# A selective-scan kernel: decays kept in SBUF, paired spreads of dt*x, softplus's rounding term on ScalarE

## The chip, the cores and the metric

The kernel runs on one core of a Trainium2 chip. The metric is the device time of one execution in microseconds; lower is better. Five engines work side by side, each through its own queue in program order, tied together by semaphores: TensorE (PE in the profile), VectorE (DVE), ScalarE (ACT), GpSimd (POOL) and SyncE (SP), which here issues the DMAs.

## What is computed

The input is x, 16 x 96 x 64 x 64 in float32. After a group norm comes a gated block with a Mamba layer of 192 channels over the 4096 pixels of each image, then a frequency-domain mixing layer and a feed-forward layer with 8-bit rounding. The part that matters here is the Mamba layer, cut to its core:

```python
dt = jax.nn.softplus(jnp.einsum('blr,dr->bld', dt_r, dt_w) + dt_b)
A = -jnp.exp(A_log)
def step(h, inp):
    dt_t, x_t, B_t, C_t = inp
    da = jnp.exp(dt_t[..., None] * A)
    h = da * h + (dt_t * x_t)[..., None] * B_t[:, None, :]
    y = jnp.einsum('bdn,bn->bd', h, C_t)
    return (h, y)
```

There are 16 states for each of the 192 channels of each image, so 16 x 192 x 16 recurrences of length 4096.

## The kernel before

The stages run one after another: group norm, the scan stage, two spectrum stages and the output stage. Only the scan stage (`scan_stage`) is touched.

It works in 64 runs (RUNS). A run is a pair of images and one eighth of their pixels, 512 positions (TC). The 2 x 192 channels of the pair lie in three tiles of 128 partitions, and each run walks 24 steps s (UN), eight for a tile. A step scans 16 channels with all 16 states, as two scans j of 128 partitions x 512 columns. What a step needs:

- the decay exp(dt*A): SyncE spreads dt from memory over the states into dtb, and ScalarE's `decay` makes two Exp passes of it (line 600), scaled by a_neg;
- the input dt*x, spread over the states. In three steps of four TensorE does it with a selection matrix (two matmul calls, each two passes, into ps_x[:, s % 2] in PSUM), and VectorE multiplies it by B in place (line 745). In every fourth step (`by_pool(s)`, s % 4 == 3, a "pool step" below) SyncE loads dt*x spread from memory into dxb in SBUF, and GpSimd multiplies it by B;
- the scan, on VectorE (line 753), from the decay, the input and the kept state hst, into one of four buffers h;
- the product of h with C, on GpSimd, into p (one operation of 128 x 1024), which TensorE sums over the states into ps_y (every second step, four groups of two matmul passes).

The decays of the 18 other steps lie in SBUF, in three buffers `da` taken in turn by `before(s)`; those of the pool steps go into PSUM, into ps_x[:, 1], which has no spread in such a step. Hence the waits. TensorE's spread for step s waits until scan s-2 is done. ScalarE's decay for a pool step is issued in its own step s and waits for scan s-2; the other decays are issued one step ahead, in step s-1, and wait for scan s-4. GpSimd's and VectorE's order of work in a step stands written out in the bodies below.

Around the steps of run r, the same engines prepare run r+1 (`pre`: projections, convolutions, silu, softplus), begin run r+2 (`conv`) and finish run r-1 (`post`); each piece is hung on a step number. The names that the change touches:

- softplus(v) is relu(v) + log(1 + e) with e = exp(-|v|). ScalarE makes |v| (ab), relu(v) (dt_), e in place of ab (step 9) and log(1 + e) (lg, step 11). The rounding term is e - ((1 + e) - 1): VectorE makes (1 + e) - 1 into xh in step 10 (line 773, step name "m"), GpSimd subtracts it from ab, adds the result to lg and that to dt_ (steps "e", "l", "d", spread over GpSimd's steps 10 to 23).
- VectorE then multiplies dt_ by xs into dtx (line 779, steps 17 and 22, and step 1 of the next run), which feeds both TensorE's spreads and SyncE's stores to dx_rows.
- xh is otherwise the input of the short convolution, with its last two columns kept.
- `Steps` is a list of names counted up on one semaphore: AC for ScalarE's preparation, DV for VectorE's, PO for GpSimd's.
- `keep_states` in ScalarE's step s copies the last column of scan s-3, after a wait for that scan.

## Time and profile before

| | us |
|---|---|
| median of 3 runs | 8970.54 (8944.15 to 8987.23) |
| profiled execution | 8934.85, its span 8932.9, mean granted clock 0.956 |
| busy in the span, TensorE | 8134.2 (91%) |
| VectorE | 7607.8 (85%) |
| GpSimd | 6440.9 (72%) |
| ScalarE | 6009.5 (67%) |
| DMA, share of 16 engines, queue 1 | 67.9% |

The page divides the span into 40 slices. The scan stage takes the slices 2 to 30, in which TensorE and VectorE stand at 9 tenths and GpSimd at 8; then GpSimd falls to 3 tenths. A busy time counts from an instruction's start to its end, with whatever it waits for in between inside the engine; idle time ahead of a group is put down to the engine whose semaphore came last. A line number can be that of a helper: 414 is every matmul of the scan stage, 789 every operation of GpSimd in it, 605 every silu. A group is named by output and inputs, so `h<-ps_x,hst,dxb` is the scan of a pool step, its decay in ps_x, and `h<-da,hst,ps_x` the scan of another step.

### The profile page before, as it was taken

The numbers are of one execution on the slowest core, as the hardware profiler recorded it, in microseconds if no ns is written. First come the engines' busy times: TensorE is split into PE (matmuls) and PEld (weight loads), VectorE is DVE, ScalarE is ACT, GpSimd is POOL, SyncE is SP. The second block draws the span as 40 slices with busy tenths as digits, with TensorE's granted clock in tenths as the row PEclk, the third lists the DMA queues.
The fourth block names the chain that finished last, engine by engine and source line by source line (L and its number), as shares of the span: only waits on it lengthen the run. The fifth ranks groups of instructions, "written<-read, shape, count | busy, mean of one in ns | idle before, by whom it ended". The sixth has DMA issues, their size and how long they took to land. (4 is left out here: it accounts for less than half of the span.)

```text
span 8932.9 us, 122160 instructions
## 1 busy us (share of the span) xinstructions
PE 8134.2 (91%) x30116; PEld 2887.5 (32%) x30116; DVE 7607.8 (85%) x9313; ACT 6009.5 (67%) x10074; POOL 6440.9 (72%) x3744
## 2 busy tenths in 40 slices
PE   2999999999999999999999999999969979979998
PEld 1222222222222222222222222222215545545554
DVE  4889899999999999999988999999867757758888
ACT  2777777777777777777776777767736645546666
POOL 0788888888888888888888888888865523333333
PEclk9999999999999999999999999999969989989999
DMA  6777777777777777777776777777758865556553
GB/s 146 186 187 190 191 198 192 196 196 197 200 189 201 200 192 193 199 198 192 195 197 185 200 193 198 197 194 197 192 143 194 187 183 148 148 129 142 121 126 92
DMA packets 869415, 1609.36 MB, mean 180 GB/s; under 512 B 81857, under 2 KB 247617, under 8 KB 858370
## 3 DMA queue, kind: packets, MB, share of 16 engines
q1 hardware_dynamic: 862594, 1530.05, 67.9%
q10 hardware_dynamic: 4608, 50.33, 1.3%
q0 software_dynamic: 1792, 25.17, 0.7%
q14 instruction: 377, 3.09, 0.1%
q8 instruction: 44, 0.72, 0.0%
HBM read 1345.18 MB, written 260.05 MB: 180 GB/s over the span
## 5 line engine op out<-in xcount | busy, mean ns | idle before, releaser
L789 POOL TENSOR_TENSOR p<-h,c_t 128x1024 f32<-128x1024 f32 x1536 | 3645.0, 2376 | 714.4 <-DVE h L753 693.4
L753 DVE TENSOR_TENSOR_SCAN h<-da,hst,ps_x 128x512 f32<-128x512 f32 x2304 | 2813.2, 1263 | 0.0
L745 DVE TENSOR_TENSOR ps_x<-ps_x,b_t 128x512 f32<-128x512 f32 x2304 | 1483.3, 689 | 458.6 <-PE ps_x L414 445.8
L414 PE MATMUL ps_pp<-xin,taps 96*128 96x512 f32 (+1 forms) x4608 | 1699.0, 608 | 29.0 <-ACT xin L702 29.0
L414 PE MATMUL ps_x<-dtx,xsel 32*128 32x512 f32 x4608 | 1407.0, 664 | 201.2 <-DVE h L753 201.2
L600 ACT ACTIVATE da<-dtb,a_neg 128x512 f32<-128x512 f32 x2304 | 1526.2, 711 | 69.6 <-issue 50.7
L789 POOL TENSOR_TENSOR dxb<-dxb,b_t 128x512 f32<-128x512 f32 x768 | 1019.5, 1327 | 152.3 <-DMA dxb<-dx_rows 151.7
L753 DVE TENSOR_TENSOR_SCAN h<-ps_x,hst,dxb 128x512 f32<-128x512 f32 x768 | 939.8, 1265 | 105.3 <-ACT ps_x L600 101.1
L414 PEld LDWEIGHTS ps_pp<-xin,taps 96*128 96x128 f32 (+1 forms) x4608 | 565.8, 162 | 1127.7 <-issue 1033.3
L414 PE MATMUL ps_pp<-xa,wm 128*128 128x512 f32 (+3 forms) x2048 | 752.9, 701 | 169.8 <-ACT zs L605 147.8
L414 PE MATMUL ps_y<-p,ysel 128*32 128x512 f32 x6144 | 864.1, 636 | 6.0 <-POOL p L789 6.0
L600 ACT ACTIVATE ps_x<-dtb,a_neg 128x512 f32<-128x512 f32 x768 | 497.6, 681 | 480.9 <-DVE h L753 480.1
L605 ACT ACT_TABLE_LOAD x449 | 576.1, 1283 | 259.9 <-POOL zs L789 247.6
L414 PEld LDWEIGHTS ps_x<-dtx,xsel 32*128 32x128 f32 x4608 | 379.2, 189 | 1107.7 <-DVE h L753 662.0
L1271 POOL TENSOR_TENSOR b_u<-b_u,b_coef 128x384 f32<-128x384 f32 x264 | 263.7, 999 | 480.5 <-DVE b_u L1247 480.5
L713 ACT ACT_TABLE_LOAD x449 | 576.1, 1283 | 8.2
L1415 POOL TENSOR_TENSOR b_out<-b_t,b_o 96x512 f32<-96x512 f32 x128 | 179.0, 1401 | 520.8 <-DVE b_o L1567 354.3
L958 POOL TENSOR_TENSOR b_sum<-b_xt,b_dl 96x512 f32<-96x512 f32 x128 | 286.2, 2237 | 248.2 <-PE b_ps_c L1051 213.9
L590 ACT ACTIVATE hst<-h,keepcol 128x2 f32<-128x2 f32 x1533 | 432.9, 286 | 7.3 <-DVE h L753 5.1
L414 PEld LDWEIGHTS ps_pp<-xa,wm 128*128 128x128 f32 (+3 forms) x2048 | 197.0, 175 | 714.5 <-issue 382.0
L639 ACT ACTIVATE xh<-ps_pp 128x512 f32<-128x512 f32 x192 | 107.7, 596 | 435.7 <-PE ps_pp L414 435.7
L1185 ACT ACTIVATE b_q<-b_q 128x384 f32<-128x384 f32 x264 | 138.0, 523 | 372.0 <-DVE b_q L1256 372.0
(155 smaller groups left out, 12409.8 us busy)
## 6 DMA issues: line engine op xcount, KB each, us to landing
dtb<-dt_rows SPq DMA_DIRECT2D x3072, 256.0 KB, 5.2
dxb<-dx_rows SPq DMA_DIRECT2D x768, 256.0 KB, 4.7
dt_rows<-dt SPq DMA_DIRECT2D x192, 256.0 KB, 3.6
dx_rows<-dtx SPq DMA_DIRECT2D x192, 256.0 KB, 5.1
b_xt<-in_x SPq DMA_DIRECT2D x32, 1536.0 KB, 13.2
b_dl<-delta_chunks SPq DMA_DIRECT2D x32, 1536.0 KB, 17.8
spectrum<-b_fa SPq DMA_DIRECT2D x128, 384.0 KB, 6.1
b_at<-spectrum SPq DMA_DIRECT2D x64, 768.0 KB, 8.8
```

The lines of the kernel that those rows point to most:

```text
L414: return nc.tensor.matmul(out, lhsT, rhs, start=start, stop=stop)
L590: nc.scalar.mul(hst[:, 2 * sv:2 * sv + 2], h[:, sv % NH, :, TC - 1], keepcol[:, 1 - pv, :])\
L600: ins = nc.scalar.activation(at, dtb[:, sv % NDT, j, :], ACT.Exp, scale=a_neg[:, 2 * sv + j:2 * sv + j + 1])
L605: return nc.scalar.activation(out, in_, ACT.Silu, bias=bias)
L713: nc.scalar.preload_act_table_set("natural_log_exp_and_others")
L745: nc.vector.tensor_tensor(bu[:, j, :], bu[:, j, :], b_t[:, par, b, :], ALU.mult)\
L753: ins = nc.vector.tensor_tensor_scan(h[:, s % NH, j, :], decay[:, j, :], bu[:, j, :], hst[:, 2 * s + j:2 * s + j + 1], ALU.mult, ALU.add)
L789: return nc.gpsimd.tensor_tensor(out, a, b, op)
L958: nc.gpsimd.tensor_tensor(ts[:, k % 2, :].rearrange("c (a n) -> c a n", a=NJ), tokens, change, ALU.add)\
L1185: nc.scalar.activation(Q[:, m, :], Q[:, m, :], ACT.Relu)
L1271: nc.gpsimd.tensor_tensor(U[:, m, :], U[:, m, :], c3, ALU.add).then_inc(biased, 1)
L1415: nc.gpsimd.tensor_tensor(of_chunk(ot[:, :], k % NCH), by_n2(t1[:, k % 8, :]), by_n2(o16[:, k % 2, :]), ALU.add).then_inc(finished, 1)
```

## The change

The decays of all steps go to `da` in SBUF, in three buffers taken by s % 3, always issued one step ahead with a wait for scan s-3. ps_x then holds spreads only, and TensorE issues those of steps 4k and 4k+1 together in step 4k, that of 4k+2 in its own step. VectorE's line 773 goes; ScalarE makes 1 + e and then 1 - (1 + e) by two Identity passes over 128 x 1536 in step 11 ahead of the Ln, and GpSimd adds the result where it subtracted.

```diff
--- before.py
+++ after.py
@@ -284,10 +284,10 @@
         T = range(3)
         PE = Steps(sem("pe_pre"), "xm0 xm1 xm2 c0 c1 c2 xp dt0 dt1 dt2 z0 z1 z2 g0 g1 g2")
         AC = Steps(sem("act_pre"), "hist xm0 xm1 xm2 xs0 xs1 xs2 xp ab0 re0 ab1 re1 ab2 re2 "
-                                   "ex ln zs0 zs1 zs2 gs0 gs1 gs2")
+                                   "ex one back ln zs0 zs1 zs2 gs0 gs1 gs2")
         PC = Steps(sem("pe_conv"), "cv0 cv1 cv2")
         AX = Steps(sem("act_conv"), "xa0 xa1 xa2")
-        DV = Steps(sem("dve_pre"), "keep m")
+        DV = Steps(sem("dve_pre"), "keep")
         DX = Steps(sem("dve_dtx"), "x0 x1 x2")
         PO = Steps(sem("pool_pre"), "e0 e1 l0 d0 e2 l1 d1 l2 d2")
         PEQ = Steps(sem("pe_post"), "mo0 mo1 mo2 op0 op1")
@@ -464,14 +464,15 @@
                             tile, m = s // 8, s % 8
                             if s % 8 == 0:
                                 wait_step(pe, DX, r, f"x{tile}")
-                            if not by_pool(s):
+                            if s % 2 == 0:
 
                                 wait(pe, h_ready, U - 1)
-                                for j in range(2):
-                                    row = 32 * (2 * (m % 2) + j)
-                                    ins = mm(ps_x[:, s % 2, j, :], xsel[row:row + 32, m // 2, :],
-                                             dtx[row:row + 32, tile, :], True, True)
-                                ins.then_inc(x_ready, 1)
+                                for v in (s, s + 1) if s % 4 == 0 else (s,):
+                                    for j in range(2):
+                                        row = 32 * (2 * (v % 2) + j)
+                                        ins = mm(ps_x[:, v % 2, j, :], xsel[row:row + 32, m // 2, :],
+                                                 dtx[row:row + 32, tile, :], True, True)
+                                    ins.then_inc(x_ready, 1)
                         if s % 2 == 1 and ((S and s >= 5) or (post and s < 5)):
 
                             late = s < 5
@@ -594,10 +595,9 @@
 
                     wait(act, dt_in[sv % NDT], (i * (UN // NDT) + sv // NDT) * 32 + 32)
 
-                    wait(act, h_ready, i * UN + sv - (1 if by_pool(sv) else NDA))
+                    wait(act, h_ready, i * UN + sv - (NDA - 1))
                     for j in range(2):
-                        at = ps_x[:, sv % 2, j, :] if by_pool(sv) else da[:, before(sv) % NDA, j, :]
-                        ins = nc.scalar.activation(at, dtb[:, sv % NDT, j, :], ACT.Exp,
+                        ins = nc.scalar.activation(da[:, sv % NDA, j, :], dtb[:, sv % NDT, j, :], ACT.Exp,
                                                    scale=a_neg[:, 2 * sv + j:2 * sv + j + 1])
                     ins.then_inc(da_ready, 1)
 
@@ -608,9 +608,7 @@
                     i1, q, nx = r + 1, r - 1, 1 - par
                     for s in range(UN):
                         U = r * UN + s
-                        if S and by_pool(s):
-                            decay(r, s)
-                        if S and s + 1 < UN and not by_pool(s + 1):
+                        if S and s + 1 < UN:
                             decay(r, s + 1)
                         if pre and s + 1 == UN:
                             decay(i1, 0)
@@ -678,8 +676,12 @@
                                 nc.scalar.activation(ab[:, :, :], ab[:, :, :], ACT.Exp, scale=-1.0).then_inc(AC.sem, 1)
                             if s == 11:
 
+                                wait_step(act, AC, i1, "ex")
+                                nc.scalar.activation(xh[:, :, 0:TC], ab[:, :, :], ACT.Identity, bias=1.0).then_inc(AC.sem, 1)
+                                wait_step(act, AC, i1, "one")
+                                nc.scalar.activation(xh[:, :, 0:TC], xh[:, :, 0:TC], ACT.Identity, bias=1.0, scale=-1.0)\
+                                  .then_inc(AC.sem, 1)
                                 wait_step(act, PO, i1 - 1, "d2")
-                                wait_step(act, AC, i1, "ex")
                                 nc.scalar.activation(lg[:, :, :], ab[:, :, :], ACT.Ln, bias=1.0).then_inc(AC.sem, 1)
                             if s in ZG_AT:
                                 for n in ZG_AT[s]:
@@ -735,11 +737,12 @@
                             b = tile if tile < 2 else s % 2
                             done = r * UD + before(s)
                             px, slot = ps_x[:, s % 2, :, :], s // 4 % NDX
+                            decay = da[:, s % NDA, :, :]
                             if by_pool(s):
-                                decay, bu = px, dxb[:, slot, :, :]
+                                bu = dxb[:, slot, :, :]
                                 wait(dve, u_pool, 2 * (r * UP + (s // 4 + 1)))
                             else:
-                                decay, bu = da[:, before(s) % NDA, :, :], px
+                                bu = px
                                 wait(dve, x_ready, done + 1)
                             for j in range(0 if by_pool(s) else 2):
                                 nc.vector.tensor_tensor(bu[:, j, :], bu[:, j, :], b_t[:, par, b, :], ALU.mult)\
@@ -767,11 +770,6 @@
                                 wait_step(dve, PEQ, q, f"mo{n}")
                                 nc.vector.tensor_tensor(gs[:, nx, n, :], (bank_b, ps_y[:, nx, :], bank_b)[n], gs[:, nx, n, :],
                                                         ALU.mult).then_inc(DVQ.sem, 1)
-                        if pre:
-                            if s == 10:
-                                wait_step(dve, AC, i1, "ex")
-                                nc.vector.tensor_scalar(xh[:, :, 0:TC], ab[:, :, :], 1.0, 1.0, ALU.add, ALU.subtract)\
-                                  .then_inc(DV.sem, 1)
                         for tile, at, mine, i, pv in ((0, 17, pre, i1, nx), (1, 22, pre, i1, nx), (2, 1, S, r, par)):
                             if s == at and mine:
                                 wait_step(dve, PO, i, f"d{tile}")
@@ -818,9 +816,9 @@
                                     .then_inc(yz_ready, 1)
                         if pre:
                             for tile in {10: (0,), 14: (1,), 18: (2,)}.get(s, ()):
-                                wait_step(pool, DV, i1, "m")
+                                wait_step(pool, AC, i1, "back")
                                 wait_step(pool, AC, i1, "ln")
-                                tt(ab[:, tile, :], ab[:, tile, :], xh[:, tile, 0:TC], ALU.subtract).then_inc(PO.sem, 1)
+                                tt(ab[:, tile, :], ab[:, tile, :], xh[:, tile, 0:TC], ALU.add).then_inc(PO.sem, 1)
                             for tile in {14: (0,), 18: (1,), 22: (2,)}.get(s, ()):
                                 wait_step(pool, PO, i1, f"e{tile}")
                                 tt(lg[:, tile, :], lg[:, tile, :], ab[:, tile, :], ALU.add).then_inc(PO.sem, 1)
```

## Rows read from the trace of the kernel before

**Rows 1.** Busy time by engine, 600 to 6200 us; first row names the columns

```profile
core 0: us, PE busy (x) PEld busy (x) DVE busy (x) ACT busy (x) POOL busy (x), PEclk, DMA share, GB/s
600.00:6200.00 5600.00, 5279.02 (x19008) 1508.67 (x19002) 5100.27 (x5397) 4080.37 (x6692) 4857.15 (x2700) 0.97 0.75 195
```

**Rows 2.** Groups by line, VectorE, 600 to 6200 us; columns as in part 5

```profile
L753 DVE TENSOR_TENSOR_SCAN h<-da,hst,ps_x 128x512 f32<-128x512 f32 x2023 | 2470.1, 1263 | 0.0
L745 DVE TENSOR_TENSOR ps_x<-ps_x,b_t 128x512 f32<-128x512 f32 x2024 | 1303.3, 689 | 386.1 <-PE ps_x L414 374.6
L753 DVE TENSOR_TENSOR_SCAN h<-ps_x,hst,dxb 128x512 f32<-128x512 f32 x676 | 827.3, 1265 | 95.0 <-ACT ps_x L600 95.0
L779 DVE TENSOR_TENSOR dtx<-dt,xs 128x512 f32<-128x512 f32 x169 | 327.8, 1939 | 0.0
...
L773 DVE TENSOR_SCALAR xh<-ab 128x1536 f32<-128x1536 f32 x56 | 96.8, 1728 | 0.0
```

**Rows 3.** Records of lines 779 and 753: minimum/median/maximum ns

```profile
L779 DVE TENSOR_TENSOR dtx<-dt,xs x192: 655/1696/5469, 210.6 to 6519.8; 128x512 f32<-128x512 f32 x192
...
L753 DVE TENSOR_TENSOR_SCAN h<-da,hst,ps_x x2023: 1243/1261/1278, 599.6 to 6193.9; 128x512 f32<-128x512 f32 x184
L753 DVE TENSOR_TENSOR_SCAN h<-ps_x,hst,dxb x676: 1250/1260/1285, 601.0 to 6196.3; 128x512 f32<-128x512 f32 x169
```

**Rows 4.** Timeline, 3218 to 3225 us; columns: start, duration, engine, line

```profile
3218.05 4.68 POOL L789 TENSOR_TENSOR p<-h,c_t 128x1024 f32<-128x1024 f32 x2
...
3219.42 5.08 DVE L779 TENSOR_TENSOR dtx<-dt,xs 128x512 f32<-128x512 f32 x1
...
3222.69 1.26 POOL L789 TENSOR_TENSOR lg<-lg,ab 128x512 f32<-128x512 f32 x1
```

**Rows 5.** Timeline, 3526 to 3531 us, the same place three runs later

```profile
3525.80 5.11 POOL L789 TENSOR_TENSOR p<-h,c_t 128x1024 f32<-128x1024 f32 x2
...
3526.80 1.91 DVE L779 TENSOR_TENSOR dtx<-dt,xs 128x512 f32<-128x512 f32 x1
```

**Rows 6.** Timeline, 3198 to 3203 us, line 779 for another tile

```profile
3199.92 0.67 DVE L779 TENSOR_TENSOR dtx<-dt,xs 128x512 f32<-128x512 f32 x1
3200.00 1.71 POOL L789 TENSOR_TENSOR dxb<-dxb,b_t 128x512 f32<-128x512 f32 x1
```

**Rows 7.** Timeline of VectorE, 3281 to 3302 us: steps 13, 16 and 17

```profile
3283.16 1.30 DVE L745 TENSOR_TENSOR ps_x<-ps_x,b_t 128x512 f32<-128x512 f32 x2 [1.72 <-PE ps_x L414]
...
3294.88 1.30 DVE L745 TENSOR_TENSOR ps_x<-ps_x,b_t 128x512 f32<-128x512 f32 x2 [1.86 <-PE ps_x L414]
...
3298.71 1.30 DVE L745 TENSOR_TENSOR ps_x<-ps_x,b_t 128x512 f32<-128x512 f32 x2 [0.18 <-PE ps_x L414]
```

**Rows 8.** Timeline of ScalarE, 3252 to 3282 us: xin, then steps 9 to 12

```profile
3252.91 2.83 ACT L702 ACTIVATE xin<-xin,coefcol 96x64 f32<-96x64 f32 x6
3255.66 1.28 ACT L600 ACTIVATE ps_x<-dtb,a_neg 128x512 f32<-128x512 f32 x2
...
3269.68 1.48 ACT L678 ACTIVATE ab<-ab 128x1536 f32<-128x1536 f32 x1
...
3273.88 1.47 ACT L683 ACTIVATE lg<-ab 128x1536 f32<-128x1536 f32 x1
...
3279.06 1.33 ACT L600 ACTIVATE da<-dtb,a_neg 128x512 f32<-128x512 f32 x2
```

**Rows 9.** Timeline, 3273 to 3282 us, TensorE and GpSimd

```profile
3275.70 1.27 POOL L789 TENSOR_TENSOR ab<-ab,xh 128x512 f32<-128x512 f32 x1
...
3277.31 3.35 PE L414 MATMUL ps_pp<-xa,wm 128*64 128x512 f32 x8 [2.37 <-ACT zs L605]
```

**Rows 10.** Groups by line, GpSimd, 600 to 6200 us

```profile
L789 POOL TENSOR_TENSOR p<-h,c_t 128x1024 f32<-128x1024 f32 x1349 | 3201.4, 2376 | 615.9 <-DVE h L753 599.0 <-PE ps_y L414 16.3
L789 POOL TENSOR_TENSOR dxb<-dxb,b_t 128x512 f32<-128x512 f32 x674 | 895.5, 1329 | 127.3 <-DMA dxb<-dx_rows 126.7
```

**Rows 11.** Records of line 984, in the stage behind the scan

```profile
L984 DVE TENSOR_TENSOR b_tp<-b_tn,b_lv x128: 672/682/2432, 6666.9 to 7169.9; 96x512 f32<-96x512 f32 x128
```

## The prediction

> **What bounds the kernel now.** I read the engine row of the page first, then the busy time of the stretch from 600 to 6200 us. It holds the scan's steady state: 56 executions of VectorE's line 773, which runs once a run, so a run is 5600 / 56 = 100.0 us. In a run TensorE is busy 5279 / 56 = 94.3 us, VectorE 91.1, GpSimd 86.7 and ScalarE 72.9, at a granted clock of 0.97 [rows 1]. No engine is saturated. They form a ring: TensorE spreads dt*x, VectorE multiplies and scans, GpSimd multiplies the states by C, TensorE sums. VectorE has the fewest idle microseconds of the engines that carry the ring step by step, so I then read its groups and what ended its idle time [rows 2]. Per run it waits 374.6 / 56 = 6.7 us for spreads of TensorE ahead of line 745, and 95.0 / 56 = 1.7 us for decays ahead of the scans of the pool steps (s % 4 == 3). The clean-up stages behind 6600 us are not touched by the change, and I give them no difference.
>
> The last thing to see is a duration and not a wait. Line 779, a tensor_tensor whose inputs dt_ and xs are both in SBUF, takes between 655 and 5469 ns for the same 512 columns. The scans, of either form, stay between 1243 and 1285 ns in 2699 records [rows 3]. Both forms now have one input in SBUF and one in PSUM.
> Three short timelines say why line 779 swings. At 3219.42 it starts 1.37 us into a GpSimd operation and ends at 3224.50, right behind the third of three operations that GpSimd runs back to back (the last ends at 3223.95) [rows 4]. At 3526.80 the same order of work gives 1.91 us: VectorE got in at the first boundary, and this time it is GpSimd's pair of products that takes 5.11 us and not 4.68 [rows 5]. At 3199.92 VectorE is there first and takes 0.67, and GpSimd's dxb takes 1.71 us where an operation of the same shape takes 1.27 [rows 6, 9]. So an operation of VectorE with two SBUF inputs and one of GpSimd exclude each other here; the later one waits for the end, and VectorE does not always get the next boundary.
>
> **What the change does, part by part (per run, then times 64 runs).**
> 1. VectorE's rounding step, line 773, goes: 96.8 us in 56 = 1.73 us [rows 2]. It sits in VectorE's own order between two scans: -1.73.
> 2. Decays of pool steps go to da instead of the PSUM slot ps_x[1]. Today ScalarE can only start them when scan s-2 is done, and the product of step s-2 must be out of that slot; VectorE waits 1.70 us a run for it [rows 2]. Afterwards decay s+1 is issued in ScalarE's step s, as for the others, with three buffers in turn (it waits for scan s-2, a step earlier relative to its use than now). The wait should go: -1.70, bounds 0 and -1.70. The other decays lose a quarter of their lead (scan sv-3 in place of sv-4); the two exponentials take 1.33 us [rows 8] and a step of VectorE two products and two scans, 2 x 689 + 2 x 1263 ns = 3.9 us [rows 2], so I take nothing for it, and up to 1.7 us if that lead is missed once a run.
> 3. Spreads for steps 4k and 4k+1 are issued together. There are as many matmuls as before; only those for 4k+1 move ahead of TensorE's other work of step 4k, and they need not wait for the pool step's scan any more. At step 13 of one run VectorE waits 1.72 us for such a spread and at step 17 0.18; at step 16, a 4k step, 1.86, which the pairing does not touch [rows 7]. The even share of six in eighteen is 2.2 us a run. Bounds 0 and -2.2; I take -1.5, near the upper one, as the two rows of one run give 1.9. TensorE's later work in step 4k (sums, projections) is behind 1.1 us more of spreads, and gets it back in step 4k+1.
> 4. ScalarE gets two Identity passes over 128x1536 in step 11, ahead of the Ln. The nearest rows are the Exp (1.48 us) and the Ln (1.47 us) over the same shape: 2 x 1.48 = 2.95 us a run. No table load comes with them: the Identity passes over xin are followed by an Exp with no load between [rows 8]. Behind them in ScalarE's queue stand the Ln, a table load, the two silus of zs and then the decays 13 and 14. Who waits: TensorE, which already stands 2.37 us for zs before it can go on to the third product and the gates, and GpSimd's first correction (ab) in step 10, which starts 0.35 us after the Ln ends and so would stand too [rows 8, 9]. Spread 13 is now ahead of that stop, spread 14 behind it, and GpSimd's 2.6 us stand is in part time in which it leaves the scans alone. Bounds 0 and +2.95; I take the middle, +1.5.
> 5. GpSimd's subtraction becomes an addition of the same shape: nothing.
> 6. The scans of pool steps now read da and dxb, both in SBUF. There are 12 a run, 827.3 / 56 = 14.8 us of VectorE [rows 2]. No row of before shows a scan with two SBUF inputs. The nearest row is line 779, and I take it: two streams from SBUF are what the three timelines have in common, and GpSimd is busy 87% of a run. Its mean is 1939 ns against 0.66 undisturbed [rows 2, 3], a wait of 1.28 us; that is my price for the first scan of each pair. The second comes directly behind the first, when GpSimd has its product p of the step before waiting; it waits nothing if VectorE keeps its turn, or one whole p (2.33 us, half of the 4.68) if not [rows 4]; half of it is 1.17. So 6 x (1.28 + 1.17) = +14.7. Bounds: below, nothing at all if scans don't exclude GpSimd; above, 4.42 + 2.33 a pair if every pair meets the case of rows 4, that is +40 us.
> 7. VectorE now arrives later at each step after a pool step, so TensorE has its spreads ready more often: of the 6.7 - 1.5 = 5.2 us of waits for TensorE that are left, half is taken as covered: -2.6 (bounds 0 and -5.2).
>
> The Trainium skill bears on term 6. Its page "SBUF — State Buffer", section "Who interferes with whom", says that a VectorE instruction with two SBUF inputs contends with a GpSimd instruction that reads SBUF, while one with at most one SBUF input does not, and that the second to issue blocks fully. The trace agrees with the first two, by line 779's 655 to 5469 ns and the scans' 1243 to 1285; that the second to come is served at the next boundary it shows only sometimes (1.91 us), and 5.08 us speaks against it.
>
> Sum: -1.73 - 1.70 - 1.5 + 1.5 + 14.7 - 2.6 = +8.7 us a run, times 64 = +555 us. The profiled execution took 8934.85 us (span 8932.9), so 9490 by its own time; it lies 36 us under the median of the three runs, 8970.5, and so 9525 against that median. One cross-check: GpSimd's 86.7 us and the 14.8 us of excluded scans make 101.5, inside a run of 108.7, so the sum is possible.
>
> **The rivals.**
> - *The scans get in at no price, and GpSimd alone sets the pace.* Then a run can't be under 101.5 us, 1.5 more than now: +96 us, about 9065. For it: at the third place of line 779 (0.67 us, rows 6) VectorE lost nothing, and a scan follows directly on another, so it may hold its turn. Against it: GpSimd stands 599 us of the stretch, 10.7 a run, for VectorE's scans [rows 10], and those waits can't all vanish. Chance 0.14.
> - *Every second scan lets a product in between, or VectorE starves as in rows 4.* With 1.28 and 2.33 for every pair the waits are 21.7 us, the run is 115.7, and the time 8970 + 64 x 15.7 = 9975; from there up to 10500 if some of the first scans miss boundaries as well. For it: GpSimd ran three operations in a row past a waiting VectorE. Against it: GpSimd gets few steps ahead of its input. Chance 0.17.
> - *Scans don't exclude GpSimd* (only plain two-input operations do, or the scan's pace leaves room). It decides at once: if the pool scans stay at 1.26 us, then terms 6 and 7 fall out and what is left is -1.73 - 1.70 - 1.5 + 1.5 = -3.4 us a run, -220 us: 8750, faster. With term 4 in full and terms 2 and 3 at nothing it would be +1.2 us a run, +80. For it: no row of before shows a scan with such inputs. Against it: line 779, and in the next stage line 984, a two-input operation too, which goes from 672 to 2432 ns [rows 11]. Chance 0.12, with 0.10 of it faster by over 0.5%.
> - *The forecast*: 0.57.
>
> **How the numbers follow.** The likeliest case gives 9525. The range leaves out the 0.12 of scans without exclusion and the upper half of the starving case: 9040 (just under GpSimd's floor) to 10000. Faster by over 0.5% (45 us, about what a measurement of this kernel can tell): 0.10. Within it: 0.02. Slower: 0.88, as all cases with exclusion start at +96.
>
> **What would show it.** In the profile after, the group of scans over da and dxb has a mean well above 1.26 us (1.26 + 1.2 = 2.5 by my price) with a wide spread, and GpSimd's p and dxb have means above 2376 and 1329 ns; the scans with ps_x stay at 1.26. Waits of VectorE for decays of pool steps are gone, waits for spreads at 4k+1 too, and line 773's group is missing. ScalarE has 128 more passes of about 1.48 us, and TensorE's wait for zs in step 12 is up to 3 us longer. The prediction is wrong if the scans over da and dxb have the old duration, or if their lengthening is eaten by waits that VectorE had anyway.

## The result and the profile after

The changed kernel takes 9369.12 us (median of 4 runs, 9361.62 to 9371.31), the kernel before 8964.14 us in the median of the four runs it has beside it. The ratio is 1.0449, with a 95% interval from 1.0422 to 1.0476: 405 us slower. The profiled execution took 9361.62 us, its span is 9359.7, its mean granted clock 0.917 (0.956 before).

The same steady state, from 600 to 6500 us, is the counterpart of [rows 1]. GpSimd issues 24 products p in a run and has 1335 in the stretch, so a run is 5900 / 55.6 = 106.1 us, 6.1 more than before.

```profile
600.00:6500.00 5900.00, 5183.24 (x18802) 1435.90 (x18803) 5517.86 (x5282) 4214.79 (x6728) 5193.20 (x2673) 0.91 0.69 183
```

Per run VectorE is busy 99.2 us (91.1 before), GpSimd 93.4 (86.7), ScalarE 75.8 (72.9), TensorE 93.2 (94.3).

VectorE's groups, the counterpart of [rows 2]:

```profile
L756 DVE TENSOR_TENSOR_SCAN h<-da,hst,ps_x 128x512 f32<-128x512 f32 x2003 | 2444.0, 1261 | 53.9 <-ACT hst L591 53.9
L756 DVE TENSOR_TENSOR_SCAN h<-da,hst,dxb 128x512 f32<-128x512 f32 x666 | 1468.3, 2245 | 0.0
L748 DVE TENSOR_TENSOR ps_x<-ps_x,b_t 128x512 f32<-128x512 f32 x2002 | 1281.1, 684 | 249.8 <-PE ps_x L414 249.8
L777 DVE TENSOR_TENSOR dtx<-dt,xs 128x512 f32<-128x512 f32 x168 | 296.2, 1763 | 0.0
...
L771 DVE TENSOR_TENSOR gs<-ps_pp,gs 128x512 f32<-128x512 f32 x110 | 74.5, 677 | 78.4 <-PE ps_y L414 40.9 <-PE ps_pp L414 37.5
```

The scans of the pool steps went from 1265 to 2245 ns in the mean; the others stayed at 1261. That is 0.98 us in each of 12 scans, 11.8 us a run. Their waits for a decay (1.7 us a run) are gone, the rounding step is gone, and the waits for TensorE's spreads fell from 6.7 to 249.8 / 55.6 = 4.5 us a run. New is 1.0 us for ScalarE's copy of the last state (hst), which frees the buffer of h that the scan writes; the wait ahead of the products of the run before (gs) is 1.4 us and was 16.2 / 59 = 0.3.

One pool step of the changed kernel, in the timeline from 3246 us and, to part the pair, from 3247.1 us (start, duration, engine, line):

```profile
3245.78 4.49 DVE L756 TENSOR_TENSOR_SCAN h<-da,hst,dxb 128x512 f32<-128x512 f32 x2
...
3246.02 3.17 POOL L787 TENSOR_TENSOR p<-h,c_t 128x1024 f32<-128x1024 f32 x1 [2.00 <-DVE h L756]
...
3246.95 3.32 DVE L756 TENSOR_TENSOR_SCAN h<-da,hst,dxb 128x512 f32<-128x512 f32 x1
```

The first scan begins at 3245.78 and takes its usual time. GpSimd's product of the step before starts 0.24 us later, should take 2.35 and takes 3.17. The second scan, from 3246.95, needs 3.32 us: it lasts until GpSimd's product is through (3249.19), and then 1.08 more. Taken one by one over 61 runs, 262 of 366 first scans took under 1.3 us, and 244 of 366 second scans over 3. The steps decide which. In steps 3, 11, 15 and 19 GpSimd is not in an operation when the first scan starts: in all 61 runs that scan keeps its 1.26 us and the second takes 3.31, 4 x 61 = 244 of each. In steps 7 and 23 GpSimd is mostly in a product already, so the first scan pays (2.7 and 3.4 us, medians); behind it the second takes 1.25 us in step 7 and 2.22 in step 23, behind a shorter operation (lg). GpSimd pays as well (counterpart of [rows 10]):

```profile
L787 POOL TENSOR_TENSOR p<-h,c_t 128x1024 f32<-128x1024 f32 x1335 | 3341.0, 2506 | 594.3 <-DVE h L756 444.2 <-PE ps_y L414 150.1
L787 POOL TENSOR_TENSOR dxb<-dxb,b_t 128x512 f32<-128x512 f32 x668 | 899.8, 1347 | 0.0
L787 POOL TENSOR_TENSOR ab<-ab,xh 128x512 f32<-128x512 f32 x168 | 306.0, 1821 | 114.6 <-ACT lg L685 114.6
```

The mean of p went from 2376 to 2506 ns, and that of the corrections ab from 1206 to 1821. The first of them now also waits for the Ln.

ScalarE's new passes and TensorE around its stand for zs, with the granted clock before and after (counterparts of [rows 8] and [rows 9]):

```profile
L680 ACT ACTIVATE xh<-ab 128x1536 f32<-128x1536 f32 x55 | 82.2, 1494 | 0.0
...
L682 ACT ACTIVATE xh<-xh 128x1536 f32<-128x1536 f32 x55 | 81.6, 1483 | 1.8
```

```profile
3351.33 1.14 PE L414 MATMUL ps_x<-dtx,xsel 32*128 32x512 f32 x8
3357.73 3.88 PE L414 MATMUL ps_pp<-xa,wm 128*64 128x512 f32 x8 [5.26 <-ACT zs L605]
3361.54 1.93 PE L414 MATMUL ps_pp<-xin,wgate 96*128 96x512 f32 x2
```

Each pass takes about 1.49 us. TensorE stands 5.26 us for zs where it stood 2.37, and the third product behind it takes 3.88 us, not 3.35. The granted clock fits that:

```profile
core 0: us, PE busy (x) PEld busy (x) DVE busy (x) ACT busy (x) POOL busy (x), PEclk, DMA share, GB/s
3357.70:3361.60 3.90, 3.87 (x9) 0.65 (x9) 2.94 (x5) 3.87 (x7) 3.90 (x3) 0.50 1.03 237
3366.50:3371.00 4.50, 4.50 (x20) 1.41 (x18) 4.38 (x5) 4.44 (x7) 1.79 (x2) 1.00 0.51 114
```

Right behind the longer stand the product runs at 0.50, TensorE's lower level of 1.2 GHz; in the kernel before the same product, behind 2.37 us, had 0.59, part of it at the upper level and part at the lower:

```profile
3277.30:3280.60 3.30, 3.29 (x9) 0.50 (x9) 3.30 (x5) 3.27 (x6) 3.28 (x2) 0.59 1.05 238
```

### The profile page after: what moved, and what is told of

It reads as the page before. It is cut to its first block and busy times, and to the rows that moved or that the text cites. A ratio compares the mean times of both kernels' runs of the same rounds, so it can differ in the third digit from the quotient of the medians.

```text
span 9359.7 us, 121441 instructions
## 1 busy us (share of the span) xinstructions
PE 8048.5 (86%) x30116; PEld 2813.8 (30%) x30116; DVE 8150.9 (87%) x9249; ACT 6218.2 (66%) x10202; POOL 6886.2 (74%) x3744
## 5 line engine op out<-in xcount | busy, mean ns | idle before, releaser
L787 POOL TENSOR_TENSOR p<-h,c_t 128x1024 f32<-128x1024 f32 x1536 | 3847.4, 2508 | 692.3 <-DVE h L756 533.1
L600 ACT ACTIVATE da<-dtb,a_neg 128x512 f32<-128x512 f32 x3072 | 2047.2, 715 | 1211.5 <-DVE h L756 1199.1
L414 PE MATMUL ps_pp<-xin,taps 96*128 96x512 f32 (+1 forms) x4608 | 1814.2, 655 | 28.9 <-ACT xin L704 28.4
L756 DVE TENSOR_TENSOR_SCAN h<-da,hst,dxb 128x512 f32<-128x512 f32 x768 | 1697.2, 2250 | 0.0
L414 PE MATMUL ps_x<-dtx,xsel 32*128 32x512 f32 x4608 | 940.4, 674 | 352.3 <-DVE h L756 352.3
L414 PE MATMUL ps_pp<-xa,wm 128*128 128x512 f32 (+3 forms) x2048 | 840.8, 810 | 394.7 <-ACT zs L605 331.2
L787 POOL TENSOR_TENSOR ab<-ab,xh 128x512 f32<-128x512 f32 x192 | 348.7, 1817 | 331.4 <-ACT lg L685 331.4
L414 PEld LDWEIGHTS ps_x<-dtx,xsel 32*128 32x128 f32 x4608 | 246.1, 189 | 981.4 <-DVE h L756 581.9
L414 PE MATMUL ps_pp<-zs,wmo 128*64 128x512 f32 (+3 forms) x768 | 311.4, 671 | 120.1 <-ACT xs L605 117.1
L777 DVE TENSOR_TENSOR dtx<-dt,xs 128x512 f32<-128x512 f32 x192 | 335.9, 1750 | 65.4 <-POOL dt L787 65.4
```

Of the source, the lines that this page charges most:

```text
L414: return nc.tensor.matmul(out, lhsT, rhs, start=start, stop=stop)
L600: ins = nc.scalar.activation(da[:, sv % NDA, j, :], dtb[:, sv % NDT, j, :], ACT.Exp, scale=a_neg[:, 2 * sv + j:2 * sv + j + 1])
L756: ins = nc.vector.tensor_tensor_scan(h[:, s % NH, j, :], decay[:, j, :], bu[:, j, :], hst[:, 2 * s + j:2 * s + j + 1], ALU.mult, ALU.add)
L777: nc.vector.tensor_tensor(dtx[:, tile, :], dt_[:, tile, :], xs[:, pv, tile, :], ALU.mult).then_inc(DX.sem, 1)
L787: return nc.gpsimd.tensor_tensor(out, a, b, op)
```

## The experiments

All ratios are against runs of the kernel before on the same chip. A difference in microseconds is the ratio's part over one times 9000, the level of the kernel before in these runs (8984.7 to 8999.9). Waits and groups come from one profiled execution of each kernel. That of the kernel before took 8934.85 us and so lies 50 to 65 us under that level, 0.8 to 1.0 us a run: where the other profile lies near the median of its own kernel, a difference of profiles comes out larger by about that much than the difference of the times.

**One part alone: the rounding term on ScalarE (e1).** From the kernel before:

```diff
+                                wait_step(act, AC, i1, "ex")
+                                nc.scalar.activation(xh[:, :, 0:TC], ab[:, :, :], ACT.Identity, bias=1.0).then_inc(AC.sem, 1)
+                                wait_step(act, AC, i1, "one")
+                                nc.scalar.activation(xh[:, :, 0:TC], xh[:, :, 0:TC], ACT.Identity, bias=1.0, scale=-1.0)\
+                                  .then_inc(AC.sem, 1)
...
-                                wait_step(dve, AC, i1, "ex")
-                                nc.vector.tensor_scalar(xh[:, :, 0:TC], ab[:, :, :], 1.0, 1.0, ALU.add, ALU.subtract)\
-                                  .then_inc(DV.sem, 1)
```

> The kernel before with only the rounding term moved to ScalarE (two Identity passes ahead of the Ln in step 11). Theory (the loss is the exclusion between GpSimd and the two-input scans): little, since VectorE loses 1.73 us a run and ScalarE's 2.95 us arrive only in part, so between -60 and +150 us against the kernel before, the pool scans stay at 1.26 us. Rival (the loss is ScalarE's new work, which holds up zs, TensorE's third product and so the spread of step 14): +250 us or more, most of the measured 405.

Measured: 9344.25 us, ratio 1.0377 (1.0351 to 1.0403), +339 us. The pool scans stay at 1260 ns, so nothing of this is the exclusion. The rival was right about this part. VectorE, ScalarE and TensorE at steps 11 to 13 of one run of e1, timelines of each engine:

```profile
3354.25 1.48 ACT L678 ACTIVATE ab<-ab 128x1536 f32<-128x1536 f32 x1
...
3358.44 1.47 ACT L682 ACTIVATE xh<-ab 128x1536 f32<-128x1536 f32 x1
3359.95 1.48 ACT L684 ACTIVATE xh<-xh 128x1536 f32<-128x1536 f32 x1
3361.34 1.47 ACT L687 ACTIVATE lg<-ab 128x1536 f32<-128x1536 f32 x1
...
3364.12 1.08 ACT L605 ACTIVATE zs<-ps_pp 128x512 f32<-128x512 f32 x2
```

```profile
3364.77 3.88 PE L414 MATMUL ps_pp<-xa,wm 128*64 128x512 f32 x8 [5.26 <-ACT zs L605]
...
3369.90 1.13 PE L414 MATMUL ps_x<-dtx,xsel 32*128 32x512 f32 x4
```

```profile
3371.07 1.30 DVE L749 TENSOR_TENSOR ps_x<-ps_x,b_t 128x512 f32<-128x512 f32 x2 [6.73 <-PE ps_x L414]
```

ScalarE has no gap between 3354.25 and the zs passes. TensorE's product starts 5.26 us late, its spread of step 13 stands behind it in its order, and VectorE waits 6.73 us for that spread where it waited 1.72 [rows 7]. The 5.0 more are 2.89 of longer stand, 1.65 by which VectorE arrives earlier without its rounding step (in the same place before, the rounding step starts at 3273.14 and the scan behind it at 3274.79), and about half a microsecond of the slower product. VectorE's groups of e1 from 600 to 6500 us, 55.7 runs:

```profile
L749 DVE TENSOR_TENSOR ps_x<-ps_x,b_t 128x512 f32<-128x512 f32 x2004 | 1289.4, 688 | 855.8 <-PE ps_x L414 847.7
L757 DVE TENSOR_TENSOR_SCAN h<-ps_x,hst,dxb 128x512 f32<-128x512 f32 x668 | 815.0, 1260 | 39.9 <-ACT ps_x L600 39.9
L778 DVE TENSOR_TENSOR dtx<-dt,xs 128x512 f32<-128x512 f32 x167 | 364.6, 2183 | 0.0
```

Waits for spreads are 15.2 us a run and were 6.7: 6.0 of the 8.5 more are at step 13 and 1.5 at step 16. Three dtx cost 0.7 more, waits for decays are down from 1.7 to 0.7, and the rounding step's 1.7 are gone. Together that is +6.5 by the profiles; the times say +5.3.

**One part alone: the decays (e2), and the decays with the paired spreads (e3).** e2 is the kernel before with

```diff
-                    wait(act, h_ready, i * UN + sv - (1 if by_pool(sv) else NDA))
+                    wait(act, h_ready, i * UN + sv - (NDA - 1))
...
-                        at = ps_x[:, sv % 2, j, :] if by_pool(sv) else da[:, before(sv) % NDA, j, :]
-                        ins = nc.scalar.activation(at, dtb[:, sv % NDT, j, :], ACT.Exp,
+                        ins = nc.scalar.activation(da[:, sv % NDA, j, :], dtb[:, sv % NDT, j, :], ACT.Exp,
```

and with the two places that go with it (the decay issued one step ahead in every step, and the scan reading da in every step) as in the diff ahead; e3 adds the paired spreads.

> The kernel before with all decays in SBUF, spreads issued one by one as before, VectorE's rounding step kept. Theory: this alone makes the scans over da and dxb wait, the second of each pair near 2.8 us on average as in the changed kernel and the first near 1.7, so +10 to +12 us of scans a run, less 1.7 for the decay wait and some of TensorE's waits: +350 to +550 us against the kernel before. Rival (ScalarE's new work is the loss): under +150 us, though the scans are longer, because VectorE had idle time to give.

> As e2, with the spreads of steps 4k and 4k+1 issued together; the difference to e2 is the pairing alone, the difference to the changed kernel is the rounding term alone. Theory: pairing gives 1.5 us a run, so 50 to 100 us under e2. Rival: VectorE now waits inside its scans and TensorE has its spreads ready in any case, so the pairing is worth under 30 us. If ScalarE's new work costs its middle price, the changed kernel stands within 100 us of this one.

Measured: e2 9298.05 us, ratio 1.0328 (1.0303 to 1.0353), +295; e3 9141.21 us, ratio 1.0162 (1.0137 to 1.0187), +146. e2 came under its expected band. Groups of VectorE from 600 to 6500 us, of e2 and then of e3:

```profile
L751 DVE TENSOR_TENSOR_SCAN h<-da,hst,dxb 128x512 f32<-128x512 f32 x670 | 1475.4, 2241 | 0.0
L743 DVE TENSOR_TENSOR ps_x<-ps_x,b_t 128x512 f32<-128x512 f32 x2010 | 1287.7, 684 | 236.1 <-PE ps_x L414 221.9
```

```profile
L752 DVE TENSOR_TENSOR_SCAN h<-da,hst,dxb 128x512 f32<-128x512 f32 x689 | 1524.1, 2250 | 0.0
L744 DVE TENSOR_TENSOR ps_x<-ps_x,b_t 128x512 f32<-128x512 f32 x2068 | 1317.0, 680 | 55.1 <-PE ps_x L414 55.1
```

The scans wait alike (2241 and 2250 ns), so the exclusion is there with the decays alone and the pairing doesn't touch it. The pairing gives 149 us, more than was expected: VectorE's waits for spreads go from 221.9 to 55.1 us in the stretch. Against e3, the changed kernel has only the rounding term more: 1.0449 - 1.0162 is 258 us, where under 100 had been expected. So, in this order, two thirds of the loss came with the rounding term and a third with decays and pairs together.

**What the second scan waits for (e5, e4).** In e5 GpSimd's product of step 4k+2 waits for the next scan too:

```diff
-                            wait(pool, h_ready, U + 1)
+                            wait(pool, h_ready, U + (2 if s % 4 == 2 else 1))
```

> The changed kernel, but GpSimd's product of steps 4k+2 waits until scan 4k+3 is done as well, so that GpSimd has nothing to start between the two scans of a pool step. Theory (the second scan waits for exactly that product): the second scans fall from a mean of 2.78 us to under 1.7, and the time moves little or falls by up to 200 us, since GpSimd gives up about 2.4 us a pool step instead. Rival (two input streams from SBUF are slow by themselves, by the memory or by other engines): the second scans keep their 2.78 us and the time rises.

Measured: 9559.56 us, ratio 1.062 (1.0594 to 1.0645), 154 us over the changed kernel. The records of line 756 in e5 (minimum/median/maximum ns):

```profile
L756 DVE TENSOR_TENSOR_SCAN h<-da,hst,dxb x768: 1246/1256/3343, 256.1 to 7200.8; 128x512 f32<-128x512 f32 x192
```

The median of the pool scans is 1256 ns, and of 732 of them 639 are under 1.3 us, among them all 366 second scans: with the product out of the way, two streams from SBUF cost nothing. The rival that they are slow by themselves is refuted. The 93 longer ones are first scans, 92 of them in steps 3 and 23 and begun while GpSimd was in its product of the step before last. The time was mis-expected: it was to fall or hardly move. GpSimd's late products are paid for behind it, above all at step 7, where VectorE waits 4.3 us a run for TensorE's ps_y.

In the first e4 kernel the product takes half the columns, and in the second it is two fills:

```diff
-                            tt(p[:, s % NPR, :, :], h[:, s % NH, :, :],
-                               c_t[:, par, b:b + 1, :].to_broadcast([128, 2, TC]), ALU.mult).then_inc(p_ready, 1)
+                            tt(p[:, s % NPR, :, 0:TC // 2], h[:, s % NH, :, 0:TC // 2],
+                               c_t[:, par, b:b + 1, 0:TC // 2].to_broadcast([128, 2, TC // 2]), ALU.mult).then_inc(p_ready, 1)
```

```diff
+                            stand_apart(pool, passed)
+                            nc.gpsimd.memset(p[:, s % NPR, 0, :], 0.0)
+                            nc.gpsimd.memset(p[:, s % NPR, 1, :], 0.0).then_inc(p_ready, 1)
```

> The changed kernel with GpSimd's product p over half the columns (2 x 256 of 2 x 512; the other half of y's sum is left out). Exclusion by whole instructions: the second scan of a pool step waits for one product, so its mean extra time falls from 1.5 us to about half, and what was 3.31 us at its upper quarter becomes about 2.2 (1.26 + 2.05 - 1.15). Rival (two SBUF streams slow each other whatever GpSimd does): 2.78 us mean and 3.31 at the upper quarter stay.

> The changed kernel with the product p replaced by two fills of the same buffer (memsets of 512 columns each; the product with C is left out), so GpSimd writes and doesn't read there. If only GpSimd's reads exclude a scan with two SBUF inputs, the first and second scans of steps 3, 11, 15 and 19 all take 1.26 us, and only dxb, ab, lg, dt and zs can still hold one up. If any GpSimd operation does, second scans still lose about the length of a fill, 0.5 to 1 us.

Scans and GpSimd's groups, first with half products, then with fills:

```profile
L757 DVE TENSOR_TENSOR_SCAN h<-da,hst,dxb 128x512 f32<-128x512 f32 x725 | 1245.2, 1757 | 0.0
```

```profile
L788 POOL TENSOR_TENSOR p<-h,c_t 128x512 f32<-128x512 f32 x1450 | 2101.5, 1449 | 1654.4 <-DVE h L757 1198.2 <-PE ps_y L415 447.9 <-ACT gs L606 4.5
```

```profile
L756 DVE TENSOR_TENSOR_SCAN h<-da,hst,dxb 128x512 f32<-128x512 f32 x724 | 940.7, 1340 | 0.0
```

```profile
L808 POOL MEMSET p<- 128x512 f32 x1446 | 757.0, 524 | 2139.4 <-DVE h L756 1567.9 <-PE ps_y L414 571.4
```

With half products the second scans of steps 3, 11, 15 and 19 go from 3.31 to 2.22 us, and the first ones of step 23 from 3.37 to 2.29, by the 1.1 us that the product is shorter; the second ones of step 23, behind lg, stay at 2.23. With fills nearly all scans take 1.26 us; the 61 longer ones that are left in 61 runs, 2.23 us, all in step 23, began behind an lg, an operation that reads. The two fills together take 2 x 0.52 us, not much less than an undisturbed half product (1.27), and hold nothing up. So a two-input scan is excluded by GpSimd's reads, not by its writes. The single executions took 8865.1 and 8706.5 us; both kernels compute only part of y or nothing of it and leave GpSimd less to do, so the times price nothing.

**Why the rounding term costs so much (e10, e6, e7, e13, e12).** e10 takes VectorE's rounding step out of the kernel before and puts nothing in its place.

> The kernel before with VectorE's rounding step (line 773) taken out and nothing in its place; GpSimd's operation is kept but subtracts ab from itself, so the rounding term is left out. It prices the 1.73 us a run that the change takes from VectorE. If they lie on the path, -110 us. If VectorE only arrives earlier at step 13, where TensorE stands behind ScalarE's zs (as e1's 6.73 us suggest: 1.72 + 2.9 + 1.7), nothing to -50 us, and VectorE's wait at step 13 grows from 1.1 us a run to about 2.5.

Measured: ratio 1.0019 (0.9993 to 1.0045). The 1.73 us a run are worth nothing that can be told from noise; VectorE's waits for spreads, 393.2 us from 600 to 6500 before, are 612.9:

```profile
L745 DVE TENSOR_TENSOR ps_x<-ps_x,b_t 128x512 f32<-128x512 f32 x2102 | 1351.9, 688 | 621.6 <-PE ps_x L414 612.9
```

That is 3.8 us a run more, about twice what was taken away: this profiled execution took 9032.7 us, 98 more than that of the kernel before, though the times differ by 0.2%. Most of it, 2.4 us, is at step 13.

e6 puts ScalarE's two passes into step 12 of the changed kernel, behind the Ln and the first two zs, and GpSimd's first correction into step 13; e7 does the same to e1.

```diff
+                            if s == 12:
+                                wait_step(act, AC, i1, "ex")
+                                nc.scalar.activation(xh[:, :, 0:TC], ab[:, :, :], ACT.Identity, bias=1.0).then_inc(AC.sem, 1)
...
-                            for tile in {10: (0,), 14: (1,), 18: (2,)}.get(s, ()):
+                            for tile in {13: (0,), 14: (1,), 18: (2,)}.get(s, ()):
```

> The changed kernel with ScalarE's two Identity passes behind the Ln and the silus of zs (step 12 in place of 11) and GpSimd's first correction three steps later; the same work, another place. Theory as the runs now stand (the passes cost by holding up zs and, through TensorE's third product, VectorE's steps 13 to 16; the longer stand also halves TensorE's clock for that product): TensorE's wait for zs falls from 5.26 to about 2.4 us, and 150 to 280 us come back, to 9110 to 9250. Rival (ScalarE or GpSimd is short of time as such): under 60 us come back.

> The kernel before with the rounding term on ScalarE in step 12, behind Ln and zs. As e6 moved TensorE's stand from the third product (5.26 back to 2.4 us) to the first convolution taps, which wait for the third zs (2.2 us a run), and gave back about 90 us, this should give back 100 to 200 of e1's 340: +140 to +240 us against the kernel before. Rival (only the place ahead of zs costs): within 60 us of the kernel before.

Measured: e6 ratio 1.0343 (1.0313 to 1.0373), 95 us under the changed kernel, less than expected; e7 ratio 1.0147 (1.0115 to 1.018), 207 us under e1 and 132 over the kernel before, a little better than expected. TensorE's groups of e6 that wait for zs:

```profile
L414 PE MATMUL ps_pp<-xin,taps 96*128 96x512 f32 x2052 | 1069.7, 661 | 126.7 <-ACT zs L605 126.7
...
L414 PE MATMUL ps_pp<-xa,wm 128*64 128x512 f32 x452 | 190.9, 938 | 134.9 <-ACT zs L605 134.9
```

The stand ahead of the product is 134.9 us in the stretch, 2.4 a run, as before the change; but the convolution taps now stand 2.2 us a run for the third zs. In e7 they do so for 0.8 us a run, and instead decays of pool steps come late, 224.2 us in the stretch and 97.9 in the kernel before, mostly that of step 15. So the place counts, and neither of the two places is free.

e12 issues the spread of step 13 in step 12 of the kernel before, ahead of the wait for zs, and no longer in step 13; e13 does the same to e1.

```diff
                             if s == 12:
+                                if S:
+                                    wait(pe, h_ready, U)
+                                    for j in range(2):
+                                        row = 32 * (2 + j)
+                                        ins = mm(ps_x[:, 1, j, :], xsel[row:row + 32, 2, :],
+                                                 dtx[row:row + 32, 1, :], True, True)
+                                    ins.then_inc(x_ready, 1)
                                 wait_step(pe, AC, i1, "zs0")
```

> The kernel before with one change in TensorE's order: the spread of step 13 is issued in step 12 ahead of the wait for zs, in time in which TensorE stands 2.37 us. VectorE's wait at step 13 (1.1 us a run on average) goes; step 14 may take part of it over. -20 to -70 us against the kernel before.

> e1 (only the rounding term on ScalarE) with the spread of step 13 issued ahead of the wait for zs, as in e12. If the loss of e1 comes in through TensorE's order (7.0 us a run of waits at step 13), a good part comes back: 100 to 250 us under e1, with a wait of 2 to 3 us left at step 14, as in the changed kernel. If ScalarE's time as such is the limit, under 40 us.

Measured: e13 9223.7 us, ratio 1.0256 (1.0223 to 1.0289), 109 us under e1: a third of e1's loss comes in by TensorE's order at step 13. Taking the spread out of the chain doesn't free VectorE from it. In e13 the scan of step 13 waits for ScalarE directly, for the copy hst, which stands in ScalarE's order behind the same passes and zs, 155.9 us in the stretch or 2.7 a run, and step 14 waits 2.5 us a run for its spread:

```profile
L764 DVE TENSOR_TENSOR_SCAN h<-da,hst,ps_x 128x512 f32<-128x512 f32 x2044 | 2493.9, 1261 | 155.9 <-ACT hst L597 155.9
```

e12 went the wrong way: ratio 1.0101 (1.0077 to 1.0126), 91 us slower where 20 to 70 less were expected. Groups of e12, VectorE then GpSimd:

```profile
L752 DVE TENSOR_TENSOR ps_x<-ps_x,b_t 128x512 f32<-128x512 f32 x2085 | 1342.8, 689 | 527.1 <-PE ps_x L414 518.2
...
L786 DVE TENSOR_TENSOR dtx<-dt,xs 128x512 f32<-128x512 f32 x174 | 378.8, 2177 | 0.0
```

```profile
L796 POOL TENSOR_TENSOR p<-h,c_t 128x1024 f32<-128x1024 f32 x1390 | 3299.0, 2376 | 790.0 <-DVE h L760 563.7 <-PE ps_y L414 225.4 <-ACT zs L612 0.4
```

The wait at step 13 is gone (1.1 us a run), but step 14 now waits 1.6 us (0.1 before) and step 16 2.0 (1.3 before). GpSimd waits 225.4 us in the stretch for TensorE's sums; that was 27.1 us in e10 and 17.3 in the kernel before. Line 786 (line 779 before) takes 2177 ns, 1947 before in the same stretch, most of it at step 22 of each run, where it races GpSimd. Which of these makes up the 91 us was not tried.

**A version against the second scan's wait (e8).** On e3, VectorE does the two products of the next step between the two scans of a pool step:

```diff
                                     hst[:, 2 * s + j:2 * s + j + 1], ALU.mult, ALU.add)
+                                if by_pool(s) and j == 0 and s + 1 < UN:
+                                    spread_times_b(r, par, s + 1)
```

> Decays in SBUF and paired spreads, VectorE's rounding step kept (as e3), and in each pool step VectorE does the two products of the next step between its two scans. GpSimd's p runs in that time. If the second scan only waits for p's end, its wait falls by the 1.2 us of the two products, 5 of 6 times a run, 6 us a run: 9141 down by 200 to 380 us, to 8760 to 8940, under the kernel before. Rival (the loss is in GpSimd's total time, or TensorE's spreads are the next limit): under 100 us.

Measured: 9534.37 us, ratio 1.0624 (1.0596 to 1.0653), 416 us over e3, where 200 to 380 less were expected. VectorE in e8, around step 7:

```profile
3206.22 1.38 DVE L757 TENSOR_TENSOR_SCAN h<-da,hst,dxb 128x512 f32<-128x512 f32 x1
3211.11 1.30 DVE L721 TENSOR_TENSOR ps_x<-ps_x,b_t 128x512 f32<-128x512 f32 x2 [3.51 <-PE ps_x L414]
3212.32 1.27 DVE L757 TENSOR_TENSOR_SCAN h<-da,hst,dxb 128x512 f32<-128x512 f32 x1
```

The second scan does take 1.27 us now. But the products in front of it wait 3.51 us for TensorE, whose spread of step 4k stands behind its other work, and the second scan, on which step 4k+3 hangs, waits with them. No kernel of this study that does all the work beats the one before.

## Why the prediction was right, and where not

The forecast was 9525 us in a range from 9040 to 10000, slower with a chance of 0.88. Measured were 9369.12 us, +405 and not +555. The sign and the mechanism of its largest term were right; but most terms had the wrong size, and the time came near the forecast because two large errors went opposite ways.

| | forecast, us a run | measured |
|---|---|---|
| term 6, scans exclude GpSimd | +14.7 | +11.8 (0.98 us, twelve times) |
| term 2, waits for decays | -1.7 | -1.7 |
| decays alone, terms 2, 6 and 7 | +10.4 | +4.6 (e2: 295 / 64) |
| term 3, pairing | -1.5 | -2.3 (e2 to e3: 149 / 64) |
| term 1, VectorE's rounding step | -1.73 | about 0 (e10) |
| terms 1 and 4, the rounding term | -0.2 | +5.3 alone (e1), +4.0 on top of e3 |
| all | +8.7 | +6.3 (405 / 64) |

- *Term 6.* Exclusion was the right reading of line 779's swing, shown by e5 and both e4 kernels. The price went wrong between the pair: I gave the first scan 1.28 us and the second 1.17. In four of six pairs the first scan loses nothing, since VectorE comes directly from the scan before and has started 0.24 us ahead of GpSimd's product, which itself waits for that scan; the second loses 2.05, the rest of the product that got its turn in between. The sum of a pair was near: 2.45 forecast, 1.96 measured.
- *Terms 2, 6 and 7 together.* Half of the gap between +10.4 and e2's +4.6 is term 6's price. VectorE's waits for TensorE fell by 6.7 - 4.0 = 2.7 us (221.9 us over 55.8 runs), as term 7 had it, so 11.8 - 1.7 - 2.7 = 7.4 us were to be expected. The profiled executions, with spans of 8932.9 and 9327.6 us, are 6.2 us a run apart and the timed ones 4.6. Those last 1.5 us come from the executions that were profiled: that of the kernel before lies 65 us under the median of its runs on this chip, and e2's 31 over its own. The 1.2 us between 7.4 and 6.2 are in part VectorE's small copy coefcol, from 531 to 140 ns, and regular scans shorter by 5 ns each; the rest stays open. With the pairing those waits fell to 1.0 us.
- *Terms 1 and 4 failed.* I took VectorE's 1.73 us as a saving because they sit in its own order, and half of ScalarE's 2.95 as a loss. The rows told otherwise when read as one chain: ScalarE works without a gap from the Exp at 3269.68 to the zs passes [rows 8], TensorE stands for those [rows 9], VectorE stands for the spread behind [rows 7]. On such a chain ScalarE's 2.95 us count in full, and what VectorE saves ahead of it only lengthens its wait: e10 gives back nothing for the 1.73. Even the upper bound of term 4, +2.95, was too low: e1 measured +5.3. On top came half a microsecond for the slower product behind the longer stand, 1.5 us at step 16 and 0.7 of dtx against GpSimd, less 1.0 of waits for decays. What the lower clock costs beyond that one product was not separated: in e2 and e3, which have no new pass, the mean clock was lower as well (0.932 and 0.938, where the kernel before had 0.950 to 0.953 on the same chip).
- *The rivals.* GpSimd's floor of 101.5 us wasn't reached (106.1). Scans without exclusion are refuted. Of the starving case only the turn in between came about, in two pairs of three; no pool scan missed a second boundary, since the longest of them took 3376 ns (the fence below). That ScalarE's chain would be most of the loss was no rival of mine; it ought to have been. That the time was near the forecast is luck: terms 2, 6 and 7 were 5.8 us a run too high (half of it the price of the exclusion), the rounding term on top of them 4.2 too low, the pairing 0.8 too weak.
- *What I said would show it* came, but for some waits: the pool scans at 2.25 us (I said 2.5), p and dxb above their old means (2506 and 1347), the waits for decays gone, 128 more passes of ScalarE, TensorE's stand for zs 2.9 us longer. The waits for spreads of steps 4k+1 are gone, but step 14 now waits 2.9 us a run, behind the zs stand.

The records of the changed kernel's pool scans (minimum/median/maximum ns):

```profile
L756 DVE TENSOR_TENSOR_SCAN h<-da,hst,dxb x768: 1251/2219/3376, 251.3 to 7001.7; 128x512 f32<-128x512 f32 x192
```

## What to carry to other kernels

Where an engine's group has a wide spread of durations at one shape, look for an operation on another engine that excludes it, and ask of each edit whether it makes more instructions of that kind: here a decay moved from PSUM to SBUF gave VectorE's scan a second SBUF input, and two pairs of scans in three then let one GpSimd product in between. Microseconds taken from an engine are worth what the next wait leaves of them; before moving work from VectorE to ScalarE, follow the chain of waits at that step through all engines and see whose work has no gap. Price interacting parts one at a time: +339 and +146 alone made +405 together, so 80 us of one loss were covered by the other.

## What the runs showed of the hardware

- Two SBUF inputs exclude a scan from GpSimd's reading operations, whole instruction by whole instruction, with turns by who comes first: 1.26 us undisturbed, 3.31 behind a product of 2.35, 2.22 behind one of 1.27, 1.26 beside fills. The Trainium skill, page "SBUF — State Buffer", section "Who interferes with whom", says just this, of reading against only writing too; these runs agree with it, with 1.26 us beside the fills, and show it for tensor_tensor_scan.
- In a pair of back-to-back scans a GpSimd product that was issued 0.24 us into the first scan runs ahead of the second, though VectorE has no gap between them: in steps 3, 11, 15 and 19 the second scan took over 3 us in all of 61 runs. The plain two-input operation of the kernel before shows that VectorE doesn't always get the turn in between: 1.91 us in [rows 5], 5.08 in [rows 4].
- Behind a stand of 5.26 us TensorE's product ran at a granted clock of 0.50 and took 3.88 us, behind one of 2.37 us at 0.59 and 3.35 us. Over the whole span the mean clock fell from 0.956 to 0.917.
